# Layer 1 of a two-layer image kernel: pairs straight and crossed in turn, the numerator one pair later, and another drain

**Profiler page.** The page is one execution under the profiler, slowest core; times in us unless marked ns, Lnnn a source line. Parts: engine busy times, 40 slices in busy tenths (PEclk is TensorE's granted clock), DMA queues, the critical chain, the costliest instruction groups (busy, mean ns, idle before and its releaser), DMA issues.

```text
span 1620.6 us, 28896 instructions
## 1 busy us (share of the span) xinstructions
PE 1563.0 (96%) x7630; PEld 963.3 (59%) x7630; DVE 1419.1 (88%) x4713; ACT 1415.8 (87%) x2968; POOL 1359.7 (84%) x1620
## 2 busy tenths in 40 slices
PE   1799999999999999999999999999999999999998
PEld 1577777776226777767523777776777777762222
DVE  6689999988898999988898999998888888859998
ACT  2799999999788999999887999999999999977875
POOL 0699999899678999999777999999999999966776
PEclk9999999999999999999999999999999999999999
DMA  8400000000252000000045100000000000001223
GB/s 299 146 1 1 1 1 1 1 1 1 95 217 105 1 1 1 1 1 1 1 164 200 53 1 1 1 1 2 1 1 1 1 1 1 1 1 53 115 119 130
DMA packets 13071, 70.13 MB, mean 43 GB/s; under 512 B 1648, under 2 KB 3056, under 8 KB 6000
## 3 DMA queue, kind: packets, MB, share of 16 engines
q1 hardware_dynamic: 10944, 67.11, 10.9%
q10 hardware_dynamic: 1968, 1.19, 0.2%
HBM read 34.74 MB, written 33.55 MB: 42 GB/s over the span
## 4 chain that ended last, share of the span: by engine, by line
PE 92%; DVE 2%; ACT 2%; DMA 1%; POOL 1%; issue 1%; SPq 0%; DVEq 0%; POOLq 0%; ACTq 0%
PE bank L374 27%; PE bank L317 25%; PE bank L321 14%; PE bank L363 9%; PE bank L364 9%; PE bank L365 9%; DMA xs<-x 1%; DVE rec L1108 1%; ACT e_swap L748 0%; ACT u L670 0%; DVE halves L980 0%; SPq L255 0%; ACT normed L640 0%; POOL ev_swap L904 0%; ACT kk L661 0%
## 5 line engine op out<-in xcount | busy, mean ns | idle before, releaser
L803 POOL TENSOR_TENSOR kk<-kk 128x512 f32<-128x512 f32 x512 | 532.6, 1040 | 54.4 <-ACT kk L661 54.1
L374 PE MATMUL bank<-kk,value_t 128*128 128x512 f32 x1024 | 522.8, 594 | 0.0
L661 ACT ACTIVATE kk<-bank,bias_kr 128x512 f32<-128x512 f32 x512 | 336.2, 681 | 4.9 <-PE bank L365 4.8
L363 PE MATMUL bank<-z_hi,wkr_hi 128*128 128x512 f32 x640 | 324.5, 507 | 4.1 <-ACT e L734 2.9
L364 PE MATMUL bank<-z_hi,wkr_lo 128*128 128x512 f32 x640 | 252.5, 395 | 0.0
L365 PE MATMUL bank<-z_lo,wkr_hi 128*128 128x512 f32 x640 | 251.8, 393 | 0.0
L1108 DVE RECIPROCAL rec<-bank 128x512 f32<-128x512 f32 x64 | 214.8, 3356 | 20.3 <-PE bank L317 19.9
L831 POOL TENSOR_TENSOR rstd<-moment,minus_half 128x8 f32<-128x8 f32 x124 | 203.0, 1637 | 23.1 <-DVE moment L991 22.7
L640 ACT ACTIVATE normed<-t,shift,rstd 128x128 f32<-128x128 f32 x512 | 211.8, 505 | 2.5 <-POOL shift L846 2.5
L1061 DVE SCALAR_TENSOR_TENSOR bank<-th,bank 128x512 f32<-128x512 f32 x128 | 89.1, 696 | 123.6 <-PE bank L374 123.6
L321 PEld LDWEIGHTS bank<-cst,normed 128*128 128x128 f32 x1024 | 127.5, 141 | 92.2 <-issue 70.8
(11 more groups left out here) (100 smaller groups left out, 3138.3 us busy)
## 6 DMA issues: line engine op xcount, KB each, us to landing
out<-xs SPq DMA_DIRECT2D x30, 1024.0 KB, 3.9
xs<-x SPq DMA_DIRECT2D x24, 1024.0 KB, 4.8
xs<-x SPq DMA_DIRECT2D x16, 512.0 KB, 11.8
out<-xs SPq DMA_DIRECT2D x2, 512.0 KB, 2.8
out<-xs SPq DMA_DIRECT2D x4, 256.0 KB, 2.3
key_t<-w_key_t ACTq DMA_DIRECT2D x1, 256.0 KB, 8.2
value_t<-w_value_t ACTq DMA_DIRECT2D x1, 256.0 KB, 18.9
cst<-consts ACTq DMA_DIRECT2D x1, 135.5 KB, 11.0
```

The lines of the kernel that those rows point to most:

```text
L363: mm(dst, wkr_hi[:, w], z_hi[:, :], start=True, stop=False)
L374: mm(bank[5][:, :], value_t[:, piece(j)], kk[:, j * TILE:(j + 1) * TILE], start=(j == 0), stop=(j == HJ - 1)).then_inc(v_done, 1)
L661: f(kk[:, j * TILE:(j + 1) * TILE], bank[3 + j % 2][:, :], ACT.Relu, bias=bias_kr[:, j:j + 1]).then_inc(relu_ready, 1)
L803: tt(k, k, k, ALU.mult).then_inc(k_ready, 1)
```

**Starting point.**

| what | us |
|---|---|
| time, median of 3 runs (lowest to highest) | 1622.26 (1622.15 to 1622.49) |
| the profiled execution's own time | 1622.42 |
| its span in the profile | 1620.6 |
| TensorE matmul busy (share of the span) | 1563.0 (96%) |
| VectorE busy | 1419.1 (88%) |
| ScalarE busy | 1415.8 (87%) |
| GpSimd busy | 1359.7 (84%) |

**Computes.**

```python
IC = C // 2                               # 64
q = jnp.einsum('jc,bct->bjt', Wq, xf)     # xf: normed image, 128 channels x pixels
k = jnp.einsum('jc,bct->bjt', Wk, xf)
v = jnp.einsum('jc,bct->bjt', Wv, xf)
ek = jnp.exp(k)
eB = jnp.exp(B)                           # 64 x 64
num = jnp.einsum('ji,bit->bjt', eB, ek * v)
den = jnp.einsum('ji,bit->bjt', eB, ek)
out = q * (num / den)
out = jnp.einsum('oj,bjt->bot', Wm, out)
x = x + out                               # in f32
```

**Patch.**

- The numerator no longer uses the other quadrants of the same pair. Even pairs use the straight quadrants for both mixes, odd pairs the crossed ones, and the numerator of a pair is put beside the denominator of the next pair, which lies in the other quadrants. The swapped exponentials go, and the value projection is no longer swapped.
- An odd pair's denominator and numerator come out with their halves exchanged; its query is projected with the halves exchanged, and the last product takes the halves accordingly.
- There are two denominator banks and one numerator bank, where there were one and two.
- In iteration p TensorE's order is now: last product of p-4, query of p-3, numerator of p-2, denominator of p-1, key and value of p.
- In the drain, the last pair's output goes to the tile `ev` in place of `o`, and the pieces of layer 0 that lie there are ordered anew. On ScalarE two of the layer 0 pieces behind layer 1 move back; on GpSimd the additions to the image go ahead of the product.

The diff, without the semaphores' declarations and with long removed blocks left out:

```diff
         e = sbs("e0 e1", TILE)
-        e_swap, v_swap, ev_swap, o = sbs("e_swap v_swap ev_swap o", TILE)
+        vv = sbs("v0 v1", TILE)
+        ev, o = sbs("ev o", TILE)
         rec, ratio = sbs("rec0 rec1", TILE), sbs("ratio0 ratio1", TILE)
         ys = sbs("ys0 ys1", TILE)
         bank = [ctx.enter_context(nc.psum_tensor(f"bank{i}", [C, TILE], F32)) for i in range(8)]
         small = bank[1]
-        k_bank, v_bank, q_bank, den_bank = (bank[i] for i in (3, 4, 2, 7))
-        num_bank = bank[5], bank[6]
+        k_bank, v_bank, q_bank, num_bank = (bank[i] for i in (3, 4, 2, 6))
+        den_bank = bank[5], bank[7]
         first_k, first_v = (k_bank, bank[0]), (v_bank, bank[1])
...
@@ -479,17 +480,17 @@
                 def need(sem_, count, each=1):
                     pair_wait(pe, sem_, b, count, each)
-                def mix(dst, x, swap):
+                def mix(dst, x, p):
                     for h in range(2):
-                        at, half = (slice(i * IC, (i + 1) * IC) for i in (h, 1 - h if swap else h))
-                        last = one(dst[at, :], exp_b[half, :], x[half, :])
+                        at, to = (slice(i * IC, (i + 1) * IC) for i in (h, (h + p) % 2))
+                        last = one(dst[to, :], exp_b[at, :], x[at, :])
                     return last
                 def query(p):
                     need(o_ready, p)
-                    project(q_bank, 0, b, p, False).then_inc(qb_done, 1)
+                    project(q_bank, 0, b, p, p % 2 == 1).then_inc(qb_done, 1)
                 def last_product(p, banks=(bank[0], bank[1])):
...
                     for h in range(2):
                         if banks[h] is bank[h]:
                             need(ys_ready, (p - 1) * 2 + h + 1, 2)
-                        half = slice(h * IC, (h + 1) * IC)
-                        one(banks[h][:, :], wm_t[half, :], o[half, :]).then_inc(ob_done, 1)
+                        half = slice((h + p) % 2 * IC, ((h + p) % 2 + 1) * IC)
+                        one(banks[h][:, :], wm_t[half, :], (ev if p == pairs - 1 else o)[half, :]).then_inc(ob_done, 1)
                 def denominator(p):
                     need(e_ready, p + 1)
-                    need(rec_ready, p)
-                    mix(den_bank, e[p % 2], False).then_inc(den_done, 1)
+                    need(rec_ready, p - 1)
+                    mix(den_bank[p % 2], e[p % 2], p).then_inc(den_done, 1)
+
+                def numerator(p):
+
+                    need(ratio_ready, p)
+                    need(ev_ready, p + 1)
+                    mix(num_bank, ev, p).then_inc(num_done, 1)
                 if images == 1:
                     wait(pe, relu_ready, g - 3, HJ)
-                project(v_of(0), 2, b, 0, True).then_inc(vb_done, 1)
+                project(v_of(0), 2, b, 0, False).then_inc(vb_done, 1)
                 wait(pe, u_ready, g)
                 project(k_of(1), 1, b, 1, False).then_inc(kb_done, 1)
-                wait(pe, z_lo_ready, g - 2)
+                wait(pe, x1_ready, g - 4)
                 denominator(0)
                 wait(pe, silu_ready, g - 1)
...
+                project(v_of(1), 2, b, 1, False).then_inc(vb_done, 1)
+                for p in range(2, pairs + 4):
+
                     if p == 2:
-                        pe.wait_ge(bias_ready, b + 1)
-                        query(0)
-                    if 2 < p < pairs:
+                        wait(pe, tanh_ready, g - 3)
+                        wait(pe, acc_ready, g - 2)
+                        numerator(0)
+                        wait(pe, z_lo_ready, g - 2)
+                        denominator(1)
+                    elif p <= pairs:
+                        if p == 3:
+                            pe.wait_ge(bias_ready, b + 1)
+                        if images > 1 and p == 6:
+                            need(o_ready, p - 3)
+                            group_norm(b + 1, 1, q_bank)
+                        if images > 1 and p == 9:
+                            need(o_ready, p - 3)
+                            pe.wait_ge(gn_dve, (norms_before(b + 1, 1) + 1) * GN_DVE)
+                            biases(q_bank, b + 1)
+                        if p > 3:
+                            last_product(p - 4)
+                        if images > 1 and p == 6:
+                            small_free(b + 1, 1)
+                        if images > 1 and p == 9:
+                            pe.wait_ge(bias_ready, b + 2)
+                        query(p - 3)
+                        numerator(p - 2)
+                        denominator(p - 1)
+                    if p < pairs:
                         if p == PAIRS:
                             pe.wait_ge(qkv_ready, b + 2)
-                        need(swap_ready, p)
+                        need(e_ready, p - 1 if p == 2 else p)
                         project(k_bank, 1, b, p, False).then_inc(kb_done, 1)
...
+                        need(v_ready, p - 1 if p == 2 else p)
+                        project(v_bank, 2, b, p, False).then_inc(vb_done, 1)
                     elif p == pairs:
-                        query(p - 2)
-                        last_product(p - 3)
+                        if more:
+                            need(e_ready, PAIRS)
+                            keys(g - 3, 0)
+                    elif p == pairs + 1:
+                        last_product(p - 4)
+                        query(p - 3)
+                        numerator(p - 2)
                         need(v_ready, pairs)
-                        project(v_bank, 0, b, pairs - 1, False).then_inc(qb_done, 1)
+                        project(v_bank, 0, b, pairs - 1, True).then_inc(qb_done, 1)
                         if more:
-                            need(ratio_ready, PAIRS - 1)
+                            need(rec_ready, PAIRS - 1)
                             values(g - 4, 0)
-                            values(g - 4, 1)
+                    elif p == pairs + 2:
+                        need(rec_ready, pairs)
+                        last_product(p - 4, (bank[7], bank[2]))
+                        if more:
                             need(ys_ready, (PAIRS - 3) * 2 + 1, 2)
                             pixels(g + 1)
                             need(ys_ready, (PAIRS - 2) * 2, 2)
                             first_back(g + 1)
...
+                            values(g - 4, 1)
                     elif more:
                         need(ys_ready, (PAIRS - 1) * 2 - 1, 2)
-                        last_product(p - 3, (bank[4], bank[7]))
+                        last_product(p - 4, (bank[4], bank[7]))
+                        need(ratio_ready, PAIRS)
+                        turned_t1(g + 1)
+                        values(g - 4, 2)
                     else:
-                        need(swap_ready, pairs)
-                        last_product(p - 3, (bank[4], bank[3]))
+                        need(e_ready, pairs)
+                        last_product(p - 4, (bank[4], bank[3]))
             whole_norm(0, 0)
             pe.wait_ge(late_loaded, LATE)
...
                             act.wait_ge(bias_ready, b + 2)
                         bias = bias_qkv[p // PAIRS]
                         need(den_done, p - 1)
+                        need(ev_ready, p - 1)
                         need(kb_done, p + 1)
                         f(e[p % 2][:, :], k_of(p)[:, :], ACT.Exp, bias=bias[:, 1:2]).then_inc(e_ready, 1)
-                        need(ev_ready, p)
-                        for h in range(2):
-                            at, half = (slice(i * IC, (i + 1) * IC) for i in (1 - h, h))
-                            last = f(e_swap[at, :], k_of(p)[half, :], ACT.Exp, bias=bias[half, 1:2])
-                        last.then_inc(swap_ready, 1)
                         need(vb_done, p + 1)
-                        f(v_swap[:, :], v_of(p)[:, :], ACT.Identity, bias=bias[:, 2:3]).then_inc(v_ready, 1)
+                        f(vv[p % 2][:, :], v_of(p)[:, :], ACT.Identity, bias=bias[:, 2:3]).then_inc(v_ready, 1)
                     if images == 1 and p == 0:
                         tanh(g - 4)
...
                 if images == 1:
                     f(warm[:, :], vec[:, 0:1], ACT.Silu)
                     relu(g - 3, 0)
-                    silu(g - 1)
                     for h in range(2):
                         need(y_ready, (pairs - 3) * 2 + h + 1, 2)
                         copy(pairs - 2, h, ys[h][:, :], (bank[7], bank[2])[h][:, :])
-                    scaled(g)
+                    silu(g - 1)
                     for h in range(2):
                         copy(pairs - 1, h, e[h][:, :], (bank[4], bank[7])[h][:, :])
+                    scaled(g)
                 else:
                     need(ob_done, (pairs - 1) * 2, 2)
...
                 if images == 1:
                     second_norm(g - 1)
                 for p in range(pairs + 1):
+                    if pair_on(p, 3, pairs):
+                        add_y(b, p - 3)
```

(54 more changed lines are left out.)

**Predicted.** The prediction took TensorE to set the pace in layer 1. Its sum was 1622.3 + 7.7 (longer periods) - 1.6 (drain) = 1628.4 us; it forecast 1628.0 us, range 1617.0 to 1633.0.

**Effect.** The kernel needs nearly the same time, 0.21% less.

The changed kernel takes 1618.95 us (median of 15 runs, 1618.74 to 1619.30) against 1622.26 us before: a ratio of 0.9979, 95% interval 0.9972 to 0.9986. It is 3.3 us faster, where 5.7 us slower was forecast, and the time lies inside the forecast range.

A forecast was written before the change was run, and what follows sets the result against it.

The forecast's parts named there:

- TensorE sets the full rhythm, and a second piece of projections costs about 0.14 us a pair: Layer 1, each pair: TensorE sets the pace; splitting the projections adds about 0.14 us, period 4.80 to 4.94 us.
- 55 pairs pay it, 7.7 us in all: Layer 1: about 55 of the 64 pairs run at the steady period; 55 x 0.14 is 7.7 us more.
- The second exponentials are worth nothing, as ScalarE has room: Layer 1, ScalarE: busy 31.36 of 40 us, so removing the second exponentials, not on the path, gains nothing.
- No gain outside the full rhythm but in the drain: Stretches ahead of layer 0: full of TensorE work, so no gain was counted there.
- The drain gives 1.6 us: Drain: last output no longer waits 0.73 us for its buffer, last reciprocals perhaps 0.9 us earlier; together 1.6 us.
- The other part of the term: Drain: numerators beside the denominators let the last reciprocals start perhaps 0.9 us earlier.
- The way to a faster kernel that the prediction named: Layer 1: tile changes cost nothing, TensorE falls below VectorE; 55 x 0.27 us less, about 1606 us; chance of faster 0.22.

**Why the prediction was wrong.**

The prediction was that the changed order makes a period of the full rhythm 0.14 us longer, 7.7 us in all, that the drain gives 1.6 us back, and that neither taking the second exponentials off ScalarE nor the start of a stretch is worth anything. It forecast 1628.0 us (its sum gives 1628.4); the kernel took 1618.95, against 1622.26 before. The main cause of the outcome is a term that the sum did not have: at the head of each stretch, in its first few pairs, the second denominator bank, the new order and the shorter work on ScalarE let TensorE start the second denominator 2.11 us behind the first, where it was 4.61. By the starts of the reciprocals the three heads gained 8.2 us, more than the 6.7 us that the full rhythm lost.

1. **TensorE sets the full rhythm, and a second piece of projections costs about 0.14 us a pair: right.** The period went from 4.80 to 4.95 us. With only the query's projection moved ahead of the last product in the old kernel, its period also went from 4.80 to 4.95 us and its time from 1622.32 to 1631.84 us. The Trainium skill, in TensorEngine Tiling (Array Packing), Key Properties, says that changing the tiling mode, not just the tile, drains TensorE. The trace agrees: the split adds one such change a pair, from three to four, and the projections take 2.88 us instead of 2.73 with the same matmuls.

2. **55 pairs pay it, 7.7 us in all: near.** TensorE's mixes come every 4.95 us in 12, 12 and 25 spacings of the three stretches, 49 in all, or 7.6 us at 0.155 us each (an estimate from these spacings). VectorE's reciprocals show it in only 41 spacings, which cost 6.7 us, as in the pairs before them VectorE is still working off TensorE's lead.

3. **The second exponentials are worth nothing, as ScalarE has room: right in the full rhythm, wrong for the kernel.** ScalarE was busy 31.36 us of 40 in a stretch of full rhythm, and the period there stays at 4.95 us with the second exponentials put back into the changed kernel, into a tile that nobody reads. But the whole kernel then took 1624.39 us, 5.4 us more. At the head of a stretch exponential, second exponentials, value, product and numerator follow one another with no finished pair in stock, and TensorE stood 1.44 us for the first product; in the last drain it stood 1.27 us for the last, against 0.55 in the changed kernel. Images 0 and 1 lost 1.1 us each between their first and last reciprocal, images 2 and 3 0.8. Taken out of the old kernel alone, the second exponentials gave 2.1 us.

4. **No gain outside the full rhythm but in the drain: wrong, and this is the step that turned the outcome.** The sum had no term for the heads. "The stretches ahead of layer 0 are full of TensorE work, so I count no gain there" rests on TensorE being busy, and a busy share does not show such a gain: in the head of image 0, from 406 to 432 us, TensorE is busy 25.37 of 26 us before and 25.64 after, while VectorE goes from 22.24 to 24.80. A mix that fills two quadrants counts the same there as one that fills four. In the old head the first numerator ran alone (410.32) and then the second denominator alone (411.20), since it had to wait until the first reciprocal had left the only denominator bank. After the change both started by 408.58, and in images 0 and 1 the next reciprocals came every 4.07 and 4.43 us instead of 4.62 to 5.67. By the reciprocals the heads gained 3.3, 3.3 and 1.6 us. The second bank is needed for nearly all of it in images 0 and 1: with the first four denominators after the opening one made to wait as for one bank, the changed kernel took 1628.62 us, 9.7 us more, and the first five spacings of image 0 took 24.95 us, against 21.79 in the changed kernel and 25.07 in the old one. The second exponentials are about a third of it in images 0 and 1: with them back these spacings took 22.86 us. The two losses overlap and do not add up to the gain. The old kernel with a second denominator bank and nothing else was not run, and what the new order of the head gives by itself, with two projections put behind the first numerator, was not parted from the bank.

5. **The drain gives 1.6 us: too much; 0.3 us was measured.** The last output starts 1611.02 - 1606.37 = 4.65 us after the last reciprocal, where it was 1614.62 - 1609.37 = 5.25. Its wait for the buffer is gone, but only 0.30 of these 0.60 us reach the end. The other part of the term, last reciprocals 0.9 us earlier by numerators beside denominators, does not show: their last spacing was 4.61 us and is 4.96. The parts between one stretch's last reciprocal and the next stretch's first gave 0.61 and 0.78 us, which were not in the sum. That start and ends together give 1.8 us, near the forecast 1.6, is chance. With the second exponentials back each of the three ends lost 0.8 us; what the reordered pieces of layer 0 give was not measured by itself.

In sum, by the reciprocals: -8.2 in the heads, +6.7 in the full rhythm, -1.8 at the start and the ends, which is -3.3 us. With the second exponentials kept, the new order is slower than the old kernel by 2.1 us (1624.39 against 1622.28). The way to a faster kernel that the prediction named, changes of tile shape that cost nothing and TensorE below VectorE at about 1606 us, is not what happened: each pair of the full rhythm still paid 0.155 us.

**What to carry to other kernels.**

A pipeline has a head and an end for each stretch, and an engine with room in the steady part can be on the chain there: read the first few periods of a stretch in the timeline by themselves before a removed operation is called free. Count the head's single buffers too; a consumer that holds the only bank turns two quadrant mixes that could run together into two that run apart. Where the array's tile shapes change, group equal shapes: one more piece cost 0.15 us a pair here. But look at what regrouping puts behind what: with the projections of the changed kernel in one piece again, the mixes stood right behind their exponentials, so the period fell only to 4.88 us, VectorE waited for the query in each pair, and the kernel took 1623.40 us, 4.5 us more than with two pieces.

**What was not expected of the hardware.**

Two quadrants alone take about as long as four. In the old head the numerator alone held TensorE from 410.32 to 411.20, 0.88 us, and the denominator alone from 411.20 to the next projection at 412.21, 1.01 us; all four quadrants together take 1.02 us in the full rhythm.

A denominator that starts behind its numerator makes the two mixes longer by about as much. In the full rhythm of the changed kernel the two start within 0.02 us and take 1.02 us. With the projections in one piece the denominator's input came 0.03 us after the numerator's start (1547.25 against 1547.22), it began 0.08 us late, and the mixes took 1.09 us. With the one-bank wait put back, one denominator of image 0 began 0.27 us late (425.67 against 425.40), and the mixes took 1.27 us, to the projection at 426.67.
